# Attention and experts on one chip: where the first sequence's normalisation, output projection and layer norm stand in the engines' programs

**Profiler page.** How to read it: one execution, slowest core, us unless ns; L and a number is a source line. 1 busy time by engine, 2 the same in 40 slices (tenths; PEclk the granted TensorE clock), 3 DMA queues, 4 the chain that set the end, 5 groups by cost and what they waited for, 6 DMA issues and landing times.

```text
span 120.8 us, 4253 instructions; the slowest of 8 cores (115.2 to 120.8 us)
## 1 busy us (share of the span) xinstructions
PE 100.1 (83%) x1378; PEld 80.9 (67%) x1378; DVE 84.3 (70%) x238; ACT 67.4 (56%) x236; POOL 50.0 (41%) x57
## 2 busy tenths in 40 slices
PE   5799688969689819999997999973995899999930
PEld 5576567959455517767764668963984799999810
DVE  5283989898759002578575645777888779999962
ACT  4112366979738006199877143882644685866740
POOL 7100000000033019999700089982543656674810
PEclk9999999999999985999999999999999999999997
DMA  2752662389934996175364133780000000000101
GB/s 65 159 37 42 165 155 62 92 193 233 356 78 137 289 341 203 44 190 59 25 201 189 14 137 87 194 68 0 8 0 3 8 0 0 0 5 3 49 3 43
DMA packets 17766, 11.90 MB, mean 98 GB/s; under 512 B 11216, under 2 KB 16720, under 8 KB 17104
## 3 DMA queue, kind: packets, MB, share of 16 engines
q1 hardware_dynamic: 17312, 8.08, 29.4%
q0 software_dynamic: 432, 3.54, 8.8%
HBM read 8.76 MB, written 2.85 MB: 96 GB/s over the span
## 4 chain that ended last, share of the span: by engine, by line
PE 59%; DVE 14%; issue 12%; DMA 7%; SPq 3%; ACT 2%; DVEq 1%; ACTq 0%
PE TB L735 7%; PE S L751 4%; PE S L712 4%; PE TB L771 3%; PE S L771 3%; PE S L701 3%; DMA wkv<-in_Wkv 3%; PE S L918 2%; PE S L714 2%; PE S L921 2%; PE S L920 2%; PE TB L894 2%; PE TB L896 2%; PE TB L895 2%; DMA y2d<-z 2%
## 5 line engine op out<-in xcount | busy, mean ns | idle before, releaser
L611 POOL TENSOR_TENSOR quads<-qbd,quads 128x256 f16<-128x256 f32 x36 | 23.9, 674 | 14.5 <-ACT quads L1049 14.3
L966 ACT ACTIVATE prob<-S,nmax 128x256 f32<-128x256 f32 (+15 forms) x64 | 23.5, 386 | 10.3 <-DVE nmax L1119 9.9
L1119 DVE TENSOR_REDUCE nmax<-S 128x2 f32<-128x512 f32 (+15 forms) x32 | 13.6, 434 | 11.8 <-PE S L717 11.8
L1049 ACT ACTIVATE quads<-qbd 128x256 f16<-128x256 f32 x36 | 14.9, 414 | 10.7 <-DVE qbd L1256 10.2
L735 PE MATMUL TB<-ident,prob 128*128 128x128 f32 x96 | 15.2, 281 | 1.4 <-ACT prob L966 1.2
L583 POOL DMA_DIRECT2D w<-in_Wup x2 | 1.2, 616 | 31.8 <-DMA evw<-in_evrows 31.8
L966 ACT ACTIVATION_READ_ACCUMULATOR prob<-S,nmax 128x1 f32 x64 | 13.8, 216 | 0.0
L918 PE MATMUL S<-wdnh,quads 128*128 128x128 f16 x64 | 11.6, 219 | 1.6 <-DVE qbd L1271 1.5
L894 PE MATMUL TB<-xTh,wuph 128*128 128x256 f16 x44 | 12.0, 273 | 0.0
L896 PE MATMUL TB<-xTh,wupl 128*128 128x256 f16 x44 | 12.0, 272 | 0.0
L895 PE MATMUL TB<-xTl,wuph 128*128 128x256 f16 x44 | 12.0, 272 | 0.0
(11 more groups left out here) (152 smaller groups left out, 272.8 us busy)
## 6 DMA issues: line engine op xcount, KB each, us to landing
w<-in_Wup POOLq DMA_DIRECT2D x2, 1152.0 KB, 10.4
w<-in_Wdn POOLq DMA_DIRECT2D x1, 1152.0 KB, 6.9
q2rep<-qd SPq DMA_DIRECT2D x1, 1024.0 KB, 8.9
evw<-in_evrows SPq DMA_DIRECT2D x1, 1024.0 KB, 11.7
y1d<-z SPq DMA_DIRECT2D x2, 512.0 KB, 6.4
y2d<-z SPq DMA_DIRECT2D x8, 128.0 KB, 2.2
q2rep<-qd SPq DMA_DIRECT2D x1, 512.0 KB, 5.3
quads<-q_by_channel SPq DMA_DIRECT2D x4, 64.0 KB, 2.9
```

The costliest lines, as they stand in the source:

```text
L611: nc.gpsimd.tensor_tensor(hidl[n % KEPT][:, :], hid[n % HELD][:, :], hidh[n % KEPT][:, :], ALU.subtract).then_inc(lo_done, 1)
L966: last = nc.scalar.activation(prob[:, PB[g]:PB[g] + W2], bank(o, n)[:, 256 * a:256 * a + W2], ACT.Exp, bias=nmax[:, g:g + 1], accum_out=su ...
L1049: nc.scalar.activation(hidh[n % KEPT][:, :], hid[n % HELD][:, :], ACT.Copy).then_inc(hi_done, 1)
L1119: nc.vector.tensor_reduce(nmax[:, 2 * j:2 * j + 2], bank(o, n)[:, :].rearrange("p (a w) -> p a w", a=2)[:, :, 0:W2], AX.X, ALU.max, negate ...
```

**Starting point.**

| | before |
|---|---|
| median of 3 runs | 123.26 us (122.93 to 126.45) |
| profiled execution, its own time | 122.39 us |
| its span, slowest core (core 5) | 120.8 us; the cores have 115.2 to 120.8 |
| busy share of the span | PE 83%, PEld 67%, DVE 70%, ACT 56%, POOL 41% |
| chain that ended last | PE 59%, DVE 14%, issue 12%, DMA 7% |
| mean granted TensorE clock of a core | 0.973 to 0.995 |
| exponential of one score group on ScalarE (L966) | mean 386 ns, and 216 ns to read its sum |

**Reference program.**

```python
x = L0_attn_x                                   # (16, 256, 128), 16 heads of 8
qkv = x @ Wattn + battn
q, k, v = ...                                   # (b, head, t, 8)
rel = tril(t - s)                               # distances, 0 above the diagonal
att = softmax(where(causal, q @ k.T / sqrt(8) + einsum('bhtd,tsd->bhts', q, embk[rel]), -inf))
y1 = einsum('bhts,bhsd->bhtd', att, v)          # "content sums"
y2 = einsum('bhts,tsd->bhtd', att, embv[rel])   # "relative sums"
x = layernorm(x + (y1 + y2) @ Wproj + bproj)
# one shared and 8 routed experts, the two best of 8 by sigmoid(x @ Wr.T + rb)
out = silu(x @ Wg.T) * (x @ Wu.T) @ Wd.T        # per expert
x = layernorm(x + shared + sum of weighted experts)
```

**Patch.** On VectorE `normalise(0)` goes behind the maxima and copies of pair step 12 of sequence 1, and the twelve `first_norm_step(0, ...)` go four each behind steps 13, 14 and 15. On TensorE `project_out(0)` goes behind the scores and turn of step 13, and `turn_rows(0)` goes from between the two relative sums of sequence 1 to right behind its content sums. No operation is added or left out.

```diff
@@ TensorE
                 for i in range(NG):
                     if SLOT[1][i] == o:
                         turn(1, i)
+                if o == 13:
+                    project_out(0)
             content(1, 0, 1)
             turn(1, NG - 2)
             content(1, 1, 1)
             turn(1, NG - 1)
-            project_out(0)
             content(1, 0, 0)
             content(1, 1, 0)
+            turn_rows(0)
             turn_sums(1)
             relative(1, 2)
-            turn_rows(0)
             relative(1, 3)
@@ VectorE
                 for i in BY_DVE[1]:
                     if SLOT[1][i] == o:
                         turned(1, i)
+                if o == 12:
+                    normalise(0)
+                if o > 12:
+                    for step in range(4 * (o - 13), 4 * (o - 12)):
+                        first_norm_step(0, step)
             for i in BY_DVE[1]:
                 if SLOT[1][i] is None:
                     turned(1, i)
             invert(1)
-            normalise(0)
-            for step in range(LayerNorm.STEPS + 2):
-                first_norm_step(0, step)
             take_y(1, 1)
```

**Outcome.** New time over old: 1.028, so slower.

The changed kernel takes 126.33 us, the median of 4 runs (125.83 to 127.14), against 123.09 us (122.27 to 126.45, 4 runs) before: ratio 1.028, 95% interval 1.016 to 1.040. It is slower; whether by more than 2%, these runs leave open. The profiled execution took 125.83 us, with a span of 124.3 us on its slowest core (core 5; the cores have 118.6 to 124.3).

A forecast was written before the change was run, and what follows sets the result against it. VectorE's in-order queue was taken to bound the change: late maxima, then exponentials, last turn and copy, put the content sums at 67.5 instead of 64.91 us; that 2.6 us reaches the end nearly whole, giving 125.9 us (124.2 to 127.2).

The forecast's parts named there:

- VectorE takes its instructions in order; the norm steps hold the maxima: VectorE, pair steps 14 and 15: norm steps now ahead delay maxima, exponentials, last turn and copy; step 15's maxima 65.5 against 61.56 us.
- GpSimd's wait shows the relative sums of sequence 0 back at 60.00 us, so normalisation can't start earlier: VectorE, start of sequence 0's normalisation: not before 60.00 us, read from GpSimd's wait for the relative sums.
- The sum up to the maxima: VectorE, normalisation start to end of step 15's maxima: 60.0 + 1.9 + 2.9 + 0.35 + 0.35 = 65.5 us.
- From the end of the maxima to the content sums: After step 15's maxima: exponentials 0.7, last turn 0.63, copy 0.6, releases some 0.1 us; content sums at 67.5 us.
- The content sums start 2.6 us later: TensorE, last content sums of the second sequence: start at 67.5 us instead of 64.91, 2.6 us later.
- Taking the projection away ahead of the last content sums is worth 0.6 us at most: TensorE, before the last content sums: moving the projection gains at most 0.6 us, since ScalarE's copy ends at 64.29 anyway.
- Everything behind them keeps its length: Everything behind the last content sums: order and length stay the same, the turned rows only swapping places.
- The delay reaches the end nearly whole: From the last content sums to the kernel's end: the 2.6 us delay carries through nearly whole.
- The down weights are split sooner, but TensorE is not seen waiting for them: Split of the down weights: comes sooner, but TensorE is not seen waiting for them; no size given.

**Why the prediction was right, and where a step of it missed.**

The main cause of the loss is VectorE's order: with the norm steps of the first sequence ahead of the maxima of pair steps 14 and 15 of the second, the exponentials, the last turn of probabilities and its copy come late, and so do the last content sums, the products of turned probabilities and values that wait for them. Without those steps there (norm steps and row turn put back, normalisation and projection left early) the kernel took 124.31 us, against 127.55 us with only the row turn put back on the same chip: the ratio to the kernel before fell from 1.048 to 1.016. In the profiles of the two the start of the last content sums went from 8.25 to 6.39 us after the start of the scores of step 13, and their length from 3.08 to 2.29. Another 0.6 us of the difference lies behind the first expert matmul, where two cores of the slower kernel waited longer for the second projection, and is not shown to be due to the norm steps. (Where no time of the trace is given, starts below count from the start of those scores, as here.) The forecast was 125.9 us (124.2 to 127.2), the measured time 126.33.

- "VectorE takes its instructions in order; the norm steps hold the maxima": right. On core 5 the scores of step 15 are done at about 61.15 us and their maxima start at 63.28. The Trainium skill's page "PSUM — Partial Sum Buffer", section "Engine vs sequencer instructions", says that the queues of ScalarE, VectorE and GpSimd are strictly first in, first out; the trace agrees, with maxima standing 2.1 us behind finished scores.
- "GpSimd's wait shows the relative sums of sequence 0 back at 60.00 us, so normalisation can't start earlier", that is 0.9 us: the row was misread. On core 5 of the changed kernel VectorE starts normalisation at 58.42 us and GpSimd, which waits for the same sums, ends its wait only at 58.94. Normalisation starts at 0.06 us on five cores, and at 0.60 to 0.88 us on the three where the sums come back late.
- The sum up to the maxima, 5.5 us from the start of normalisation to the end of the maxima of step 15: it measured 5.2 us (58.42 to 63.60). The maxima of step 14 run in a gap that the norm steps leave, so most of the 0.35 us added for them was too much.
- From the end of the maxima to the content sums, 2.0 us: too small. On core 5 the exponentials (0.73 us), the turn and the copy (0.60) have the lengths that were added up, but for the turn, which took 1.09 us instead of 0.63 at a lower clock. The four handovers between the engines take 0.70 us together, where the prediction had 0.1.
- "The content sums start 2.6 us later": 2.39 us in the mean of the cores, 2.07 to 2.09 us on the five where the sums of the first sequence are back in time, and 3.13 us on core 5, of which 0.58 is the late normalisation and 0.46 the slow turn. That 2.6 is close is in part luck, as the three errors above (0.6 and 0.3 us too much, 0.6 us too little) nearly cancel.
- "Taking the projection away ahead of the last content sums is worth 0.6 us at most": it is worth nothing. With normalisation and projection early and the norm steps late the sums start at 6.1 us or more, 0.3 us later than before. On a core with its sums in time the last turn starts at 4.51 us instead of 3.87, as the projection now stands ahead of scores on which that turn hangs.
- "Everything behind them keeps its length": this step failed. TensorE's granted clock, 1.00 (2.4 GHz) in the content sums of the kernel before, fell to between 0.50 (1.2 GHz) and 0.61 there on six of eight cores, after waits of 1.8 and 0.94 us with one turn between them; the sums took 2.99 to 3.57 us there and 1.87 on the other two, 1.02 us more in the mean. With the two waits filled by matmuls that nothing reads, they took 1.87 us on all eight, at clock 1.00, on two chips.
- "The delay reaches the end nearly whole": right. From the first expert matmul to the end the cores take 47.8 us in the mean, before and after. TensorE's wait ahead of the second projection is about as long as before (2.56 us before, 2.39 after on core 5). From the scores of step 13 to the end the cores take 65.41 us instead of 61.98, 3.43 more.
- "The down weights are split sooner, but TensorE is not seen waiting for them": right. The split starts at 65.62 instead of 69.86 us on core 5, and no time comes back.

So the 3.43 us came from 2.39 us of later start and 1.02 us of clock in the mean, where the prediction had 2.6 and none. The time of the slowest core rose by 3.24 us. The range held with luck: the changed kernel, run once more, took 128.39 us, ratio 1.046, which is above the range. Its projection came 0.83 us late in the mean of the cores instead of 0.25, so the delay by late sums changes from run to run. How much of the clock's 1.0 us reaches the measured time is open: the kernel filled with wide matmuls ended 0.9 us sooner in the mean of its profiled cores, but its median is only 0.34 us lower, with overlapping intervals.

**What to carry to other kernels.**

Before small dependent steps are moved from the tail of an engine's program into a busy loop, see what that engine produces next in the loop, and who waits for it: here 4.5 us of norm steps (65.16 to 69.66 us on core 5 of the kernel before) had a free place behind the last maxima and none ahead of them. Moved work brings its own waits along: a wait for a DMA that costs nothing at the end of a stage holds up everything behind it in the middle, here by 0.25 us in the mean of the cores in one profile and 0.83 in another. A chain through several engines is priced with its handovers, here 0.7 us for four. And a new wait of TensorE is priced with the clock of what follows it, as well as with its own length.

**What the runs showed of the hardware that was not expected.**

TensorE's clock fell after rather short waits: 1.8 and 0.94 us ahead of the content sums lowered it on six cores, while 0.70 us in the kernel before, or 0.94 us with the norm steps back (on three cores with another of 0.7 to 1.0 us ahead of the projection), left it at 1.00 on all eight. With 1.09 and 0.94 us, where four of the norm steps stayed early, it fell on three cores of eight. The same waits do not always act: core 0 and core 1 of the changed kernel both waited 1.8 and 0.94 us, and had clocks of 0.58 and 1.00 in the sums. The Trainium skill's page "TensorE: Matmul & The Clock Gate", Part 1, says that the monitor behind the clock looks at a free-running window, so that the moment of a change varies between runs of one kernel; two cores with equal waits and unequal clocks agree with that, though no run here shows that this is the reason.

TensorE also halts at full clock without a releaser in the profile: 1.38 us inside the content sums on one core with the norm steps back, and 0.77 us inside the filling matmuls on core 2 of the kernel filled with narrow ones. With the norm steps back the sums took 2.44 to 3.83 us instead of 1.87 on three cores, and that is 0.4 us of the mean. It strikes some cores and not others; the cause is open.
